# The passages into the SwiGLU stage and into the last quantized layer are reordered, and one rounding changes its engine

**Profile.** One profiled execution on the slowest core, in us unless ns is written; L12 is line 12 of the kernel. 1 busy time (PEld: TensorE's weight loads), 2 busy tenths in 40 slices (PEclk: granted clock), 3 DMA queues, 4 the chain that ended last, 5 costly groups with the idle time before them and its releaser, 6 DMA issues.

```text
span 230.7 us, 5811 instructions; the slowest of 8 cores (229.1 to 230.7 us)
## 1 busy us (share of the span) xinstructions
PE 203.7 (88%) x2329; PEld 173.2 (75%) x2329; DVE 162.6 (70%) x395; ACT 131.5 (57%) x275; POOL 114.5 (50%) x138
## 2 busy tenths in 40 slices
PE   0075799899999999999999999999989998999992
PEld 0072489886979999999998977666679987898351
DVE  0798999665654677745556797998775685579991
ACT  2198660362626666546654737778758707766542
POOL 1378101299460059978972154999710049703500
PEclk9999999999999999999999999999999999999999
DMA  6999999999821004764000195000011000000001
GB/s 154 303 341 327 330 341 311 360 318 326 259 72 72 0 3 136 198 212 139 0 3 0 31 297 163 1 3 0 3 3 6 0 0 3 3 1 7 0 0 45
DMA packets 11738, 27.52 MB, mean 119 GB/s; under 512 B 4094, under 2 KB 5246, under 8 KB 10688
## 3 DMA queue, kind: packets, MB, share of 16 engines
q1 hardware_dynamic: 11472, 26.33, 36.6%
q0 software_dynamic: 240, 0.83, 1.2%
HBM read 26.86 MB, written 0.26 MB: 118 GB/s over the span
## 4 chain that ended last, share of the span: by engine, by line
PE 59%; DVE 22%; POOL 7%; ACT 4%; issue 4%; DMA 3%; DVEq 0%; POOLq 0%; ACTq 0%
PE moe_ps_g L1464 8%; PE moe_ps_u L1464 7%; PE moe_ps_y L1487 6%; PE causal_ps_s L2187 3%; PE ca_ps_s L1879 3%; DMA wkv_xs<-in_x_all 3%; PE ca_ps_o L1892 3%; PE ret_ps_bank L197 2%; POOL experts_low L894 2%; PE ca_ps_m L1859 2%; PE ca_ps_q L1906 2%; PE causal_ps_p L2195 2%; POOL experts_low L1334 2%; PE swi_ps_y L1487 2%; DVE wkv_xs L543 1%
## 5 line engine op out<-in xcount | busy, mean ns | idle before, releaser
L1334 POOL TENSOR_TENSOR experts_low<-ahead_moe_raw,experts_high 128x768 fp32r<-128x768 f32 x18 | 35.1, 1967 | 19.7 <-ACT experts_high L1281 19.7
L197 PE MATMUL wkv_ps_free<-all_ones_bf 128*128 128x128 bf16 x280 | 18.4, 230 | 12.5 <-POOL wkv_shift L480 12.5
L197 PEld LDWEIGHTS wkv_ps_free<-all_ones_bf 128*128 128x128 bf16 x280 | 17.7, 104 | 12.9 <-issue 12.8
L1727 DVE TENSOR_REDUCE ca_neg_max<-ca_ps_m 128x2 fp32r<-128x512 f32 x32 | 20.5, 685 | 2.1 <-PE ca_ps_m L1859 2.0
L1808 ACT ACTIVATE ca_prob<-ca_ps_s 128x512 f32<-128x512 f32 x32 | 16.7, 602 | 5.2 <-PE ca_ps_s L1879 4.8
L1379 DVE TENSOR_TENSOR moe_hid_l<-moe_hid,moe_hid_h 128x512 fp32r<-128x512 f32 x12 | 14.2, 1193 | 7.5 <-ACT moe_hid_h L1315 7.4
L894 POOL TENSOR_TENSOR experts_low<-ahead_moe_raw,experts_high 128x768 fp32r<-128x768 f32 x8 | 16.3, 2065 | 1.2 <-DVE ret_yn L854 1.0
L1281 ACT CAST experts_high<-ahead_moe_raw 128x768 fp32r<-128x768 f32 x18 | 15.0, 833 | 1.9 <-PE moe_ps_y L1487 1.9
L1343 DVE TENSOR_TENSOR moe_silu<-moe_silu,moe_ps_u 128x512 f32<-128x512 f32 x12 | 8.2, 687 | 10.7 <-ACT moe_silu L1287 10.7
L1487 PE MATMUL moe_ps_y<-experts_high,moe_hid_h 128*128 128x256 f32 x52 | 14.8, 285 | 0.4 <-DVE moe_hid_l L1423 0.4
L2153 ACT ACTIVATE causal_prob<-causal_ps_s,causal_neg 128x128 f32<-128x128 f32 x32 | 11.4, 373 | 6.3 <-DVE causal_neg L2077 6.3
(11 more groups left out here) (399 smaller groups left out, 634.9 us busy)
## 6 DMA issues: line engine op xcount, KB each, us to landing
ahead_moe_raw<-in_moe_w SPq DMA_DIRECT2D x13, 768.0 KB, 6.3
swi_w_swi_raw<-in_swi_w SPq DMA_DIRECT2D x1, 2304.0 KB, 10.6
wkv_xs<-in_x_all SPq DMA_DIRECT2D x4, 512.0 KB, 7.9
all_v<-in_ctx SPq DMA_DIRECT2D x2, 1024.0 KB, 13.0
all_vt<-in_ctx_t SPq DMA_DIRECT2D x1, 2048.0 KB, 24.3
all_bit_wq<-in_ca_k SPq DMA_DIRECT2D x1, 1024.0 KB, 17.3
ahead_ret_pack<-in_ret_pack SPq DMA_DIRECT2D x1, 1024.0 KB, 20.2
all_bit_raw<-in_bit_gate_w SPq DMA_DIRECT2D x1, 1024.0 KB, 22.0
```

The lines of the kernel that those rows point to most:

```text
L197: nc.tensor.matmul(bank[:, 0:P], g.ones_bf[:], g.ones_bf[:], start=True, stop=True)
L1334: nc.gpsimd.tensor_tensor(g.low[:, t % ring], g.moe_raw[:, t % RAW], g.high[:, t % ring], ALU.subtract).then_inc(low_ready, 1)
L1727: nc.vector.tensor_reduce(neg_max[:, u % 2, :, m, MAXROW:MAXROW + 1], ps_m[(NBLK * u + m) % 3][:], AX.X, ALU.max, negate=True).then_inc(ma ...
```

**Timings so far.**

| | before |
|---|---|
| measured time, median of 3 (lowest to highest) | 234.13 us (233.74 to 234.48) |
| the profiled execution: its own time | 232.55 us |
| the profiled execution: span of the slowest core (all cores) | 230.7 us (229.1 to 230.7) |
| TensorE matmul busy | 203.7 us (88%) |
| VectorE busy | 162.6 us (70%) |
| ScalarE busy | 131.5 us (57%) |
| GpSimd busy | 114.5 us (50%) |

**Reference program.**

```python
def _layernorm(x, axis=-1, eps=1e-05):
    m = jnp.mean(x, axis=axis, keepdims=True)
    v = jnp.var(x, axis=axis, keepdims=True)
    return (x - m) / jnp.sqrt(v + eps)
...
# x (16,128,256), ctx_2048 (16,128,256), float32
x = x + jnp.tanh(g_xattn[0]) * _L0_xattn_ref(16, 128, 256, L0_xattn_time_decay, L0_xattn_time_first, _layernorm(x, axis=-1), ctx_2048)
...
x = x + jnp.tanh(g_xattn[2]) * _L2_xattn_ref(_layernorm(x, axis=-1), ctx_2048)
x = x + jnp.tanh(g_ffn[2]) * _L2_ffn_ref(_layernorm(x, axis=-1), L2_ffn_gate_w, L2_ffn_up_w, L2_ffn_down_w, L2_ffn_gate_s, L2_ffn_up_s, L2_ffn_down_s)
x = x + jnp.tanh(g_xattn[3]) * _L3_xattn_ref(_layernorm(x, axis=-1), ctx_2048, ctx_2048)
x = x + jnp.tanh(g_ffn[3]) * _L3_ffn_ref(_layernorm(x, axis=-1), L3_ffn_gate_w, L3_ffn_gate_b, L3_ffn_val_w, L3_ffn_val_b, L3_ffn_out_w, L3_ffn_out_b)

# _L2_ffn_ref (704 hidden)
g, u = einsum(x, gate_w) * gate_s, einsum(x, up_w) * up_s
out = einsum(silu(g) * u, down_w) * down_s

# _L3_xattn_ref: 16 heads of 16, keys and values are the context
scores = jnp.einsum('bhqd,bhkd->bhqk', q, kj) * SCALE
scores = jnp.where(causal, -jnp.inf, scores)
out = softmax(scores) @ v

# _L3_ffn_ref (1024 hidden)
def bit_linear(x, w, b):
    gamma_x = jnp.clip(jnp.max(jnp.abs(x), axis=-1, keepdims=True), 1e-05, None)
    scale_x = 127.0 / gamma_x
    x_dq = jnp.clip(jnp.round(x * scale_x), -128.0, 127.0) / scale_x
    gamma_w = jnp.clip(jnp.mean(jnp.abs(w)), 1e-05, None)
    w_dq = jnp.clip(jnp.round(w / gamma_w), -1.0, 1.0) * gamma_w
    return jnp.einsum('bsd,hd->bsh', x_dq, w_dq) + b
gate = jax.nn.silu(bit_linear(x, gate_w, gate_b))
val = bit_linear(x, val_w, val_b)
return bit_linear(gate * val, out_w, out_b)
```

**Patch.**

1. Channel attention: VectorE clips half 1 before it adds row 0 (`clips(2, 3)`), and the clip that stood just before row 1's addition moves ahead of `normalise(3)`. In the input of SwiGLU the clip that filled the wait for row 1's root moves behind the lower part of the input.
2. SwiGLU: ScalarE rounds the sixth weight half behind the stage's last casts and no longer before its first silu.
3. Causal attention: the last group's four transposes start one by one as their exponentials are done, into two banks, and VectorE and ScalarE copy half each.
4. Last layer, row 0: GpSimd makes the centred row, VectorE rounds it before it weighs row 1's attention, and TensorE transposes it before row 1's result. The scales of row 0 follow the weighing. The bias sums of GpSimd go to the end.
5. Last layer: row 0's gated products are rounded by ScalarE behind row 1's silus (before: by VectorE between row 1's two products).

```diff
@@ -1169,10 +1169,9 @@
         nc, g = self.nc, self.g
         last = NT - 1
         self.norm.sums(nc, dve, [last])
-        self.last_clips(6)
         self.normed(dve, last)
         self.lower(dve, last)
-        self.last_clips(7)
+        self.last_clips(6, 7)
         for n in range(4):
             w = weight_half(g.bit_raw, 4 + n // 2)
             if n % 2 == 0:
@@ -1189,10 +1188,11 @@
         nc.scalar.preload_act_table_set("silu_and_others")
         act.wait_ge(g.clipped, 8)
         round_half(nc, g, 3).then_inc(self.late_rounded, 1)
-        for i in (4, 5):
-            act.wait_ge(self.late_clipped, 2 * (i - 3))
-            round_half(nc, g, i).then_inc(self.late_rounded, 1)
-        act.wait_ge(self.late_rounded, 4)
+        self.round_late(act, 4)
+
+    def round_late(self, act, i):
+        act.wait_ge(self.late_clipped, 2 * (i - 3))
+        round_half(self.nc, self.g, i).then_inc(self.late_rounded, 1)
 
     def tensor(self, pe):
         nc, g = self.nc, self.g
@@ -1324,6 +1324,9 @@
             nc.scalar.copy(of_row(hid_h[:, LAST % 2], r), of_row(hid[:, LAST % 2], r)).then_inc(row_high, 1)
         if routed:
             sum_sizes(nc, act, g, 2)
+        else:
+            source.round_late(act, 5)
+            act.wait_ge(source.late_rounded, 4)
 
     @block.gpsimd
     def _(pool):
@@ -1762,16 +1765,15 @@
             maximum(k, 3)
         queries_with_max(NU - 1)
         normalise(2)
-        clips(2)
+        clips(2, 3)
         added(0)
         dve.wait_ge(stats_done, 1)
         following.norm.sums(nc, dve, [0])
-        clips(3)
+        clips(4)
         following.normed(dve, 0)
-        clips(4)
+        clips(5)
         normalise(3)
         following.lower(dve, 0)
-        clips(5)
         added(NT - 1)
         dve.wait_ge(stats_done, NT)
 
...
@@ -2089,9 +2093,14 @@
             nc.vector.tensor_tensor(placed[:, n % 2], each, where, ALU.mult).then_inc(placed_ready, 1)
 
         def transposed(n):
-            dve.wait_ge(pt_made, n + 1)
+            units = GRP
+            if n < NGC - 1:
+                dve.wait_ge(pt_made, n + 1)
+            else:
+                dve.wait_ge(last_pt_made, 1)
+                units = GRP // 2
             wait(dve, o_made, n - 1)
-            nc.vector.tensor_copy(pt[:, n % 2], ps_p[n % 2][:]).then_inc(odd_pt_ready, 1)
+            nc.vector.tensor_copy(pt[:, n % 2, 0:units], ps_p[n % 2][:, 0:units]).then_inc(odd_pt_ready, 1)
 
         def weighed(r):
             dve.wait_ge(factor_ready, r + 1)
@@ -2118,9 +2127,10 @@
                 added(0)
                 dve.wait_ge(stats_done, 1)
                 bit.norm.sums(nc, dve, [0])
-        bit.centred(dve, 0)
+        bit.peaked(dve, 0)
+        bit.rounded_input(dve, 0)
         weighed(1)
-        bit.rounded_input(dve, 0)
+        bit.scales(dve, 0)
         added(1)
         dve.wait_ge(stats_done, NT)
         bit.vector(dve)
@@ -2158,6 +2168,9 @@
                 transposed(n - 1)
             if n == HALF + 1:
                 factors_taken(0)
+        act.wait_ge(last_pt_made, 2)
+        act.wait_ge(o_made, NGC - 2)
+        nc.scalar.copy(pt[:, 1, GRP // 2:GRP], ps_s[0][:, GRP // 2:GRP]).then_inc(last_pt_ready, 1)
         factors_taken(1)
         bit.scalar(act)
 
@@ -2195,10 +2208,21 @@
                 ins = nc.tensor.transpose(ps_p[n % 2][:, i], prob[:, n % 2, i], g.ident[:])
             ins.then_inc(pt_made, 1)
 
+        def last_transposes():
+            n = NGC - 1
+            pe.wait_ge(odd_pt_ready, n // 2)
+            for i in range(GRP):
+                pe.wait_ge(prob_ready, n * GRP + i + 1)
+                ins = nc.tensor.transpose((ps_p[1] if i < GRP // 2 else ps_s[0])[:, i], prob[:, 1, i], g.ident[:])
+                if i % 2:
+                    ins.then_inc(last_pt_made, 1)
+
         def values(n):
 
             pe.wait_ge((even_pt_ready, odd_pt_ready)[n % 2], n // 2 + 1)
             for i in range(GRP):
+                if n == NGC - 1 and i == GRP // 2:
+                    pe.wait_ge(last_pt_ready, 1)
                 b, h = divmod(n * GRP + i, CH)
                 for tile in range(P // QW):
                     part = slice(tile * QW, (tile + 1) * QW)
@@ -2228,15 +2252,17 @@
                 queries(1)
             if n == HALF + 3:
                 result(0)
-            if within(n - 1, NGC):
+            if within(n - 1, NGC - 1):
                 transposes(n - 1)
-            if n == NGC:
-                factors(NGC - 1)
             if within(n - 2, NGC):
                 if n - 2 < NGC - 1:
                     factors(n - 2)
+                if n == NGC:
+                    last_transposes()
+                    factors(NGC - 1)
                 values(n - 2)
-        keep_busy(nc, g, ps_s[1][:, 0], 6)
+        keep_busy(nc, g, ps_s[1][:, 0], 4)
+        bit.queries(pe, 0)
         result(NT - 1)
         bit.tensor(pe)
 
...
@@ -2300,7 +2327,9 @@
         self.silu_ready = ph.sem("silu_ready")
         self.hid_ready = ph.sem("hid_ready")
         self.inv_h_ready = ph.sem("inv_h_ready")
-        self.h_ready = ph.sem("h_ready")
+        self.h_ready = [ph.sem(f"h_ready{r}") for r in range(NT)]
+        self.magic = ph.sb("magic", [P, 1])
+        self.magic_ready = ph.sem("magic_ready")
         self.ht_made = ph.sem("ht_made")
         self.ht_ready = ph.sem("ht_ready")
         self.y_made = ph.sem("y_made")
@@ -2328,6 +2357,14 @@
 
         nc, step = self.nc, self.step
         step(nc.vector.tensor_scalar(self.cen[:, r], self.g.x[:, r], self.norm.mean(r), None, ALU.subtract))
+        self.peak_of(r)
+
+    def peaked(self, dve, r):
+        dve.wait_ge(self.centre_ready, r + 1)
+        self.peak_of(r)
+
+    def peak_of(self, r):
+        nc, step = self.nc, self.step
         step.on(nc.vector.tensor_reduce(self.peak[:, r:r + 1], self.cen[:, r], AX.X, ALU.max, apply_absolute_value=True))
 
     def rounded_input(self, dve, r):
@@ -2390,7 +2427,7 @@
             dve.wait_ge(self.inv_h_ready, r + 1)
             for i in range(2):
                 nc.vector.tensor_scalar(hid[:, r, half(i)], hid[:, r, half(i)], inv_h[:, r:r + 1], MAGIC_ROUND,
-                                        ALU.mult, ALU.add).then_inc(self.h_ready, 1)
+                                        ALU.mult, ALU.add).then_inc(self.h_ready[r], 1)
 
         def out_scaled(r):
             step.on(nc.vector.tensor_tensor(self.scale_h[:, r:r + 1], size_h[:, r:r + 1], self.out_scale[:, r:r + 1],
@@ -2403,7 +2440,6 @@
                                            self.base[:, r], ALU.mult, ALU.add).then_inc(g.x_ready, 1)
 
         self.norm.sums(nc, dve, [1])
-        self.scales(dve, 0)
         self.centred(dve, 1)
         self.rounded_input(dve, 1)
         self.scales(dve, 1)
@@ -2419,7 +2455,6 @@
         product(1, 0)
         after(sized)
         inverse(0)
-        rounded(0)
         out_scaled(0)
         half_peak(1, 0)
         product(1, 1)
@@ -2463,6 +2498,11 @@
         inverses(1)
         silu(1, 0)
         silu(1, 1)
+        act.wait_ge(self.magic_ready, 1)
+        act.wait_ge(self.inv_h_ready, 1)
+        for i in range(2):
+            nc.scalar.activation(self.hid[:, 0, self.half(i)], self.hid[:, 0, self.half(i)], ACT.Identity,
+                                 bias=self.magic[:], scale=self.inv_h[:, 0:1]).then_inc(self.h_ready[0], 1)
         for r in range(NT):
             for i in range(2):
                 act.wait_ge(self.ht_made, 2 * r + i + 1)
@@ -2486,16 +2526,26 @@
             split(nc.gpsimd.tensor_tensor(rest, rest, parts[:, 1, 0:1], ALU.subtract))
             nc.gpsimd.tensor_copy(parts[:, 2], rest.to_broadcast([P, PARTS])).then_inc(self.parts_ready, 1)
 
+        nc.gpsimd.memset(self.magic[:], MAGIC_ROUND).then_inc(self.magic_ready, 1)
         pool.wait_ge(g.bias_loaded, 16)
         nc.gpsimd.tensor_scalar(self.gated_bias[:], g.out_bias[:], g.gates[:, 7:8], None, ALU.mult).then_inc(
             self.bias_gated, 1)
+        pool.wait_ge(self.norm.var_ready, self.norm.base + 1)
+        nc.gpsimd.tensor_scalar(self.cen[:, 0], g.x[:, 0], self.norm.mean(0), None, ALU.subtract).then_inc(
+            self.centre_ready, 1)
         self.norm.on_gpsimd(nc, pool, g, [0])
-        pool.wait_ge(self.bias_gated, 1)
-        with_bias(0)
         inverse_parts(0)
         self.norm.on_gpsimd(nc, pool, g, [1])
         inverse_parts(1)
-        with_bias(1)
+        pool.wait_ge(self.bias_gated, 1)
+        for r in range(NT):
+            with_bias(r)
+
+    def queries(self, pe, r):
+        pe.wait_ge(self.q_ready, r + 1)
+        for h in range(CH):
+            ins = self.nc.tensor.transpose(self.ps_q[r][:, h], self.rnd[:, r, h * P:(h + 1) * P], self.g.ident[:])
+        ins.then_inc(self.qt_made, 1)
 
     def tensor(self, pe):
         nc, g = self.nc, self.g
@@ -2503,12 +2553,6 @@
         out_w = g.bit_wq[2].rearrange("p (h n) -> p h n", n=C)
         ps_g, ps_v, half = self.ps_g, self.ps_v, self.half
 
```

(15 more changed lines are left out.)

**Predicted.** The prediction took three short stretches to be bound by chains between engines: into SwiGLU, out of causal attention, and at the end. Its terms: 234.13 - 0.7 + 0.25, about 233.65 us, range 232.9 to 234.4.

**Effect.** Slower: a run takes 0.76% more time than it did.

The changed kernel is slower: ratio 1.0076 to the kernel before (95% interval 1.005 to 1.0102). The medians of all 21 runs of each are 236.32 us (233.04 to 250.69) and 233.57 us (232.16 to 234.48). The profiled execution of the changed kernel took 233.87 us.

What follows compares the result with a forecast made beforehand.

Steps and rivals of the forecast that it cites:

- The clip ahead of row 1's addition: Into SwiGLU: moving VectorE's 0.68 us clip elsewhere lets row 1's addition start at 167.2, not 167.54; 0.35 us gained.
- TensorE's wait in SwiGLU: SwiGLU: ScalarE's silus start one 1.16 us rounding earlier, removing TensorE's wait at 178.00; a second 0.36 us gained.
- The end of causal attention: Last group finishes about 0.4 us earlier, but VectorE waits for GpSimd; row 1 starts the last layer about 0.2 us later.
- The rounding on ScalarE: Last layer: VectorE loses a 0.88 us rounding, but TensorE reaches row 1's transposes at about 224.6, not 224.36; stretch loses 0.25 us.
- the strongest way to a slower kernel: Last layer: 0.5 us more before row 1, 0.3 us more behind ScalarE's roundings: 234.5 us; slower by over 0.3% had 0.13.

**Why the prediction missed: the clock fell.**

The forecast was 233.65 us, a little faster than the 234.13 us measured by then; the kernel became slower by a ratio of 1.0076 (1.005 to 1.0102), medians of 236.32 against 233.57 us. The main cause is that TensorE's clock falls from 2.4 to 1.2 GHz in the last layer on about half of the cores: 85 of 165 core records of the changed kernel are at a mean clock of 0.983 or less, and 3 of 190 of the kernel before in two later sessions. In the profiled execution the three cores that fell needed 2.0 to 3.35 us longer from row 1's rounded input to the end, and the slowest of eight cores sets the time. The five that did not fall were faster than before: 59.18 to 59.22 us from row 1's addition ahead of SwiGLU to the end, against 59.88 to 59.97 us. With 14 filler matmuls put ahead of row 1's transposes and reciprocals, and nothing else altered, 0 of 116 records were that low (in the two later sessions, without the changed kernel itself beside it) and the ratio was 0.9984 (0.9938 to 1.003).

**The clip ahead of row 1's addition: 0.35 us.** Right. From the last evacuation of channel attention but one to that addition it took 167.54 - 163.81 = 3.73 us before and 166.19 - 162.82 = 3.37 us after.

**TensorE's wait in SwiGLU: 0.36 us.** Right in direction, mis-sized. From row 1's addition ahead of SwiGLU to the one behind it the kernel gained 18.47 - 17.39 = 1.08 us. 0.43 us of that is GpSimd's root, 0.98 us beside a VectorE clip and 0.55 us without; with the changes around SwiGLU alone it was 0.55 us on all eight cores as well. The forecast took the root's 0.98 us as its length and not as a wait. The Trainium skill, page "SBUF — State Buffer", section "Who interferes with whom", says that VectorE in a mode with two ports and GpSimd exclude each other for a whole instruction. The traces agree in the lengths: the longer root starts 0.16 us behind the start of a clip of 0.75 us. In which mode the clip ran they do not show. The other 0.63 us is the wait itself: from the stage's first gate product to TensorE's last wait in the stage it took 11.92 to 11.95 us on the eight cores before and 11.30 to 11.33 after. The forecast went by the idle time of 0.36 us that the trace gives behind the modelled end of a matmul; from start to start the two matmuls lay 0.77 us apart, and after the change 0.24 us.

**The end of causal attention: row 1 0.2 us later.** Right. Row 0's input was rounded 0.95 us earlier, measured from the last exponential, row 1's attention was weighed 2.75 us behind it and not 2.13, and row 1's input was rounded 7.64 us behind it and not 7.48. One term in it was too large: the last group's value products ended 0.21 us earlier behind that exponential (1.78 and not 1.99 us), where the forecast had 0.4.

**The rounding on ScalarE: no gain, and 0.25 us lost over the passage and the end.** Nearly right: 0.34 us at full clock (7.64 + 11.16 against 7.48 + 10.98). The two roundings took 1.51 us and not 1.2. Put back on VectorE, with the fillers in both kernels, the end came 0.2 us earlier (59.14 against 59.34 us behind row 1's addition ahead of SwiGLU, means of eight cores). The detour that the forecast had named as the strongest way to a slower kernel, 0.5 us more ahead of row 1 and 0.3 us more behind ScalarE's roundings, came about in small part only: the roundings were 0.3 us longer than forecast, but row 1 was 0.16 us later, and the whole lost 0.34 us.

**The step that failed is the silent one: that TensorE gets through the last layer at 2.4 GHz.** The sum has no term for the clock, and the way to the other side was sought in GpSimd's and ScalarE's waits. The page of the kernel before showed full clock in every slice, and I took that as given; it shows one core, and two others of the same execution were at half clock between 18.7 and 23.2 us, so the page said nothing of the margin. The forecast itself had row 0 going 1 us earlier and row 1 0.2 us later, and it never mentioned the 14 filler matmuls that the diff takes out. Each alone did little: 14 fillers fewer in the kernel before gave 0 low records of 24; the new order with the old fillers gave 6 of 34. Together the distance between the two rows' first gate products grew from 3.94 to 4.68 us, with no filler in it, and half the records were low. On the core that fell first TensorE was at 1.00 until 215.1, and busy for 1.36 of the 2 us from 214.0; on two cores that did not fall it was 1.35 and 1.36 of 2 us in the same stretch of their program. The Trainium skill, page "TensorE: Matmul & The Clock Gate", section "What's actually happening", holds that "the default state is throttled, and activity releases the throttle", and that the chip judges by windows that run free of the kernel's start. The traces agree in so far as cores with the same instructions part ways, 3 of 8 in one execution.

At full clock the changes before causal attention are worth about 1.4 us (0.36 + 1.08) and the rest takes 0.34 us back. Even with the clock held, that gain could not be shown as time. With the 14 fillers ahead of row 1 the steps leave 0.36 + (59.91 - 59.34) = 0.93 us of it, and the mean span of a core was 0.46 us shorter (230.01 against 230.47 us). Cores reach SwiGLU up to 4.6 us apart in one execution (165.6 to 170.2 us in one trace), and 166.4 to 168.8 us in the kernel before with fewer fillers. What makes that spread, and what takes the rest of the 0.93 us, wasn't looked into.

**What to carry to other kernels.**

When an order is changed so that one tile's work starts earlier and the next one's later, TensorE's thin stretch between them grows; count it, and look for fillers that the change removes, before the steps on the other engines are summed. Put fillers where TensorE waits, not where they stood before: 14 matmuls ahead of row 1 ended the falls, the same number ahead of row 0 left some. A granted clock of 1.00 in one profile says nothing of the margin; read the clock of every core in every run.

**What the runs showed of the hardware.**

- The clock fell without any long pause of TensorE: on core 2 of the changed kernel the longest wait in the 8.5 us from the last exponential to the fall was 0.54 us, and the engine counts as busy for 7.49 of these 8.52 us. From the last exponential to row 1's first gate product it is busy for 7.63 of 8.95 us on core 4, which did not fall. In the kernel before with fewer fillers it was 7.77 of 8.79 us, with a wait of 0.6 us, and nothing fell; in the changed kernel with the old fillers it was 8.28 of 8.94 us on the core that fell. So the busy share of the trace does not tell them apart; what goes with the falls over the kernels measured is the distance between the rows with no filler in it. How much of the distance and how much of the missing fillers it takes was not separated further.
- Once down, it stayed down for 10.2 us on core 2 (215.1 to 225.4), though TensorE counts as busy for all of the 8 us from 216 to 224.
- GpSimd's root of 128x1 values takes 0.98 us beside a VectorE clip of 128x1024 values and 0.55 us beside nothing.
- Falls are not tied to the last layer: in both kernels some cores were at half clock between 17 and 26 us of the span (2 of 8 before, 5 of 8 after, in one execution each), and with the fillers ahead of row 1 one of eight was from 166.0 to 169.4 us.
